# The two chains of a QR in an eight-core kernel: operand forms, waits and order of the updates

### Which function is being tuned?

```python
def _rotation(cond, W, b):
    v = jax.nn.silu(cond) @ W.T + b
    iu, ju = jnp.triu_indices(D, k=1)
    A = jnp.zeros((cond.shape[0], D, D), dtype=v.dtype)
    A = A.at[:, iu, ju].set(v).at[:, ju, iu].set(-v)
    return expm(A)
U, _ = jnp.linalg.qr(P)          # P: 288 x 64
R = _rotation(cond, W, b)
z = jnp.einsum('btn,nd->btd', x, U)
z_rot = jnp.einsum('btd,bde->bte', z, R)
x_rot = x + jnp.einsum('btd,nd->btn', z_rot - z, U)
...
x = _L0_cond_ref(x, cond_1152, L0_cond_P, L0_cond_W, L0_cond_b)
x = _L1_cond_ref(...)            # attention, mixture of 4 experts
x = _L2_cond_ref(...)            # attention with normed q and k, MLP
x = _L3_cond_ref(...)            # attention, MLP
```

### What was edited?

ScalarE's product of the Gram factor and the norm also adds column s of A, as the activation's bias, and so waits for the update of A of the step before. VectorE's denom, signed and the Gram factor become one scalar_tensor_tensor each, with one per-partition scalar, and the last step of the multiplier becomes a plain tensor_tensor product. The wait on the norm ahead of denom and two others go. The Gram factor of the next step is made after the update of A rather than before it, and the Gram inverse after the multiplier. The exponential's first stage moves from step 27 of the loop to step 33.

```diff
--- before.py
+++ after.py
@@ -203,7 +203,7 @@
         ROT_ROUNDS = -(-RD * RD // CW)
         LAST = RD - 1
         MODS_AT = (5, 11, 17, 23, 30, 36)
-        EXPM_FROM = 27
+        EXPM_FROM = 33
         STAGES = TERMS + SCALINGS + 1
         Z_AT = tuple(range(43, 55))
         ZW = CH // 2
@@ -279,9 +279,13 @@
             for s in range(LAST):
                 act.wait_ge(g_inv, s + 1)
                 act.activation(nrm[:, s:s + 1], psG[0:RD, s % 2, 0:1], ACT.Sqrt).then_inc(n_ok, 1)
+                act.wait_ge(t_ok, s + 1)
                 act.wait_ge(n_ok, s + 1)
-                act.wait_ge(t_ok, s + 1)
-                act.activation(along[:, s:s + 1], elim[:, s:s + 1], ACT.Identity, scale=nrm[:, s:s + 1]).then_inc(tn_ok, 1)
+                if s:
+                    act.wait_ge(upd_a, s)
+                else:
+                    act.wait_ge(a_in, 16)
+                act.activation(along[:, s:s + 1], elim[:, s:s + 1], ACT.Identity, bias=A[:, s:s + 1], scale=nrm[:, s:s + 1]).then_inc(tn_ok, 1)
                 if s - 7 in MODS_AT:
                     r = MODS_AT.index(s - 7)
                     act.wait_ge(c_mm, r + 1)
@@ -333,8 +337,8 @@
             def gram_factor(s):
 
                 dve.wait_ge(g_inv, s + 1)
-                dve.wait_ge(upd_g, s + 1)
-                dve.tensor_scalar(elim[:, s:s + 1], G[:, s:s + 1], inv_g[:, s:s + 1], below[:, s:s + 1], ALU.mult, ALU.mult).then_inc(t_ok, 1)
+                dve.scalar_tensor_tensor(out=elim[:, s:s + 1], in0=G[:, s:s + 1], scalar=inv_g[:, s:s + 1], in1=below[:, s:s + 1],
+                                         op0=ALU.mult, op1=ALU.mult).then_inc(t_ok, 1)
 
             def gram_update(s):
 
@@ -358,32 +362,25 @@
                 dve.wait_ge(row_a, s + 1)
                 if s < LAST:
                     dve.tensor_scalar(minus, lead, -1.0, None, ALU.mult).then_inc(dv, 1)
-                    dve.wait_ge(n_ok, s + 1)
-                    dve.wait_ge(dv, before + 1)
-                    dve.tensor_scalar(denom, lead, minus, nrm[:, s:s + 1], ALU.max, ALU.add).then_inc(dv, 1)
                 dve.tensor_scalar(signs[:, s:s + 1], lead, 0.0, -2.0, ALU.is_ge, ALU.mult).then_inc(dv, 1)
                 if s == LAST:
                     break
-                dve.wait_ge(dv, before + 2)
+                dve.wait_ge(dv, before + 1)
+                dve.scalar_tensor_tensor(out=denom, in0=lead, scalar=minus, in1=nrm[:, s:s + 1], op0=ALU.max, op1=ALU.add).then_inc(dv, 1)
+                dve.wait_ge(dv, before + 3)
                 dve.reciprocal(inverse, denom).then_inc(dv, 1)
+                dve.wait_ge(tn_ok, s + 1)
+                dve.scalar_tensor_tensor(out=signed, in0=signs[:, s:s + 1], scalar=A[:, s:s + 1], in1=along[:, s:s + 1],
+                                         op0=ALU.mult, op1=ALU.add).then_inc(dv, 1)
+                dve.wait_ge(dv, before + 5)
+                dve.tensor_tensor(step, signed, inverse, ALU.mult).then_inc(xs, 1)
                 if s + 1 < LAST:
                     gram_inverse(s + 1)
-
-                dve.wait_ge(dv, before + 3)
-                dve.wait_ge(upd_a, s)
-                dve.scalar_tensor_tensor(out=signed, in0=signs[:, s:s + 1], scalar=1.0, in1=A[:, s:s + 1],
-                                         op0=ALU.add, op1=ALU.mult).then_inc(dv, 1)
-                dve.wait_ge(dv, before + 5)
-                dve.wait_ge(tn_ok, s + 1)
-
-                dve.tensor_scalar(step, signed, along[:, s:s + 1], inverse, ALU.add, ALU.mult).then_inc(xs, 1)
-                if s + 1 < LAST:
-                    gram_factor(s + 1)
                 dve.wait_ge(xs, s + 1)
-
                 dve.scalar_tensor_tensor(out=A[:, s + 1:RD], in0=psA[0:RD, 1:RD - s], scalar=step, in1=A[:, s + 1:RD],
                                          op0=ALU.mult, op1=ALU.add).then_inc(upd_a, 1)
                 if s + 1 < LAST:
+                    gram_factor(s + 1)
                     gram_update(s + 1)
                 if s + 1 == LAST:
 
```

### What does the profiler show before the change?

How to read it: one execution, slowest core, us unless ns; L and a number is a source line. 1 busy time by engine, 2 the same in 40 slices (tenths; PEclk the granted TensorE clock), 3 DMA queues, 4 the chain that set the end, 5 groups by cost and what they waited for, 6 DMA issues and landing times. The chain is left out here.

```text
span 1431.0 us, 20215 instructions; the slowest of 8 cores (1417.0 to 1431.0 us)
## 1 busy us (share of the span) xinstructions
PE 1193.7 (83%) x7391; PEld 778.6 (54%) x7391; DVE 835.1 (58%) x1912; ACT 628.4 (44%) x945; POOL 257.3 (18%) x183
## 2 busy tenths in 40 slices
PE   4796788999988699797997779999999659778975
PEld 2353654344434588696997645444443338755444
DVE  5787675767772744837334564747586172543634
ACT  2222425665665233232333434556666324344563
POOL 1000311010100261606001311001000030156123
PEclk9999989999998677799998877989999879978697
DMA  6532020201102042100000020202020301012130
GB/s 154 138 83 67 1 59 5 76 20 44 43 14 91 18 153 87 70 18 0 1 0 2 0 57 7 55 1 56 7 56 3 116 23 44 1 32 57 44 111 9
DMA packets 20934, 65.28 MB, mean 46 GB/s; under 512 B 6952, under 2 KB 11032, under 8 KB 18916
## 3 DMA queue, kind: packets, MB, share of 16 engines
q1 hardware_dynamic: 18532, 60.45, 15.1%
q0 software_dynamic: 2304, 3.54, 1.1%
HBM read 42.55 MB, written 0.33 MB: 30 GB/s over the span
## 5 line engine op out<-in xcount | busy, mean ns | idle before, releaser
L1051 DVE TENSOR_REDUCE a_stats<-a_psM 128x1 f32<-128x512 f32 x520 | 330.3, 683 | 122.0 <-PE a_psM L1178 92.5
L916 ACT ACTIVATE a_shared<-a_psS 128x1024 f32<-128x1024 f32 (+1 forms) x320 | 284.9, 938 | 179.9 <-PE a_psS L1204 179.0
L1693 DVE TENSOR_TENSOR g_gl<-g_g,g_gh 128x512 fp32r<-128x512 f32 (+1 forms) x99 | 86.4, 875 | 188.6 <-ACT g_g L1661 188.4
L1178 PE MATMUL a_psM<-a_kh,a_qz 64*128 64x512 f32 x469 | 172.5, 493 | 15.1 <-DVE a_stats L1051 3.9
L1218 PE MATMUL a_psO<-a_shared,a_v 128*32 128x512 f32 (+1 forms) x1280 | 168.5, 601 | 0.8 <-ACT a_shared L916 0.7
L1204 PE MATMUL a_psS<-a_qr,a_kr 55*128 55x512 f32 (+1 forms) x640 | 153.9, 430 | 8.9 <-ACT a_shared L916 3.8
L1178 PEld LDWEIGHTS a_psM<-a_kh,a_qz 64*128 64x128 f32 x469 | 71.4, 196 | 154.9 <-DVE a_stats L1051 122.5
L1204 PEld LDWEIGHTS a_psS<-a_qr,a_kr 55*128 55x128 f32 x640 | 85.1, 203 | 42.0 <-ACT a_shared L916 23.8
L1660 ACT ACTIVATE g_gh<-g_psU,f_b1e 128x512 fp32r<-128x512 f32 (+1 forms) x63 | 41.5, 659 | 122.7 <-PE g_psU L1722 122.6
L1737 PE MATMUL g_psA<-f_W2H,g_gh 128*128 128x288 f32 x234 | 72.6, 310 | 13.6 <-DVE g_gl L1693 10.0
L1737 PE MATMUL g_psA<-f_W2L,g_gh 128*128 128x288 f32 x234 | 72.1, 308 | 0.0
(11 more groups left out here) (316 smaller groups left out, 2395.6 us busy)
## 6 DMA issues: line engine op xcount, KB each, us to landing
r_wc<-in_w_cond SPq DMA_DIRECT2D x6, 1741.5 KB
f_raw<-in_w SPq DMA_DIRECT2D x5, 1728.0 KB, 8.6
f_raw<-in_w SPq DMA_DIRECT2D x6, 1296.0 KB, 11.2
room<-in_wqkv SPq DMA_DIRECT2D x3, 2304.0 KB, 9.0
a_qr<-a_qh SPq DMA_DIRECT2D x64, 72.0 KB
a_kr<-a_kh SPq DMA_DIRECT2D x64, 72.0 KB
a_qz<-a_qh SPq DMA_DIRECT2D x64, 36.0 KB
a_qr<-a_ql SPq DMA_DIRECT2D x32, 72.0 KB
```

The source lines that it names most:

```text
L916: act.activation(probs[kt % 2][:, 2 * pr:2 * pr + 2, :], psS[:, 2 * pr:2 * pr + 2, 0:QW], ACT.Exp, scale=SCALE).then_inc(ex, 1)
L1051: r = dve.tensor_reduce(mx[:, h * TPW + t, c:c + 1], ps, AX, ALU.max)
L1178: r = pe.matmul(ps, qz[n % 2][rows, h % 2, t * P:(t + 1) * P], kh[unit % 2][rows, keys], start=True, stop=True)
L1693: dve.tensor_tensor(gl[:, g % GS, :], g32[:, g % GS, :], gh[:, g % GS, :].bitcast(F32), ALU.subtract).then_inc(glow, 1)
```

### How fast was the old version?

| | before |
|---|---|
| median of 3 (us) | 1434.05 (1431.87 to 1434.66) |
| profiled execution: time / span of slowest core (us) | 1432.7 / 1431.0 |
| PE busy | 1193.7 us, 83% |
| DVE busy | 835.1 us, 58% |
| ACT busy | 628.4 us, 44% |
| 0 to 100 us: PE / DVE / ACT busy (us) | 67.2 / 71.6 / 24.6 |
| 0 to 100 us: granted clock, DMA share | 1.00, 0.58 |
| A updated in the loop, first and last start (us) | 11.5 and 140.1 |

### What was expected?

The prediction took the first 140 us to be bound by 63 dependent steps between VectorE and TensorE: 44 steps times 0.37 = 16 us, less 1 us; 1434 - 15 = 1419 us, 8 in 10 between 1411 and 1427 us.

### What happened to the run time?

New time over old: 0.9906, so faster.

The changed kernel took 1425.27 us in the median of 13 runs (1413.49 to 1430.1), the kernel before 1440.43 us in 13 runs beside it: a ratio of 0.9906, with a 95% interval of 0.9877 to 0.9934, which is 13.5 us less (0.0094 x 1440.43; 9.5 to 17.7 us by the interval). The ratio compares the executions in the chip's faster state alone, so it isn't the quotient of the two medians, which lie 15.2 us apart. The median of 1434.05 us that stands at the head of this study is that of the first three of those runs of before. The profiled execution took 1420.8 us.

A forecast was written before the change was run, and what follows sets the result against it.

The forecast's parts named there:

- The length of the new path: VectorE's minus, denom, reciprocal, signed, step before the update of A: 0.87 us in place of 1.24, 0.37 us less per step.
- The factor on the path: Three two-scalar operations, 270 ns against 133 ns each, stand ahead of the update of A; the Gram factor moves behind it.
- The steps that share TensorE: Steps 33 to 41, conditioning products with the exponential: TensorE is the limit, with no idle time, so about 2.0 us stays.
- Steps with a z product and the exponential: Steps 43 to 51 of the loop: 2.2 us expected, a loss of about 1 us over six steps.
- The exponential's start: The exponential now runs in steps 33 to 51 of the loop, stated without a gain or cost of its own.
- The strongest way to come out slower: Products want their sixth block of columns 13 us sooner; an 18 us wait gives 1437 us; chance of slower overall 0.03.
- 44 ordinary steps: Loop steps that get the shorter VectorE path in full: 44 times 0.37 = 16 us gained.
- the 0.5 us to spare: ScalarE's product, now carrying the column of A, ends about 0.5 us before VectorE wants it.

### Why was the prediction right, and where its terms were off?

**The main cause.** The kernel became about 1% faster (ratio 0.9906, interval 0.9877 to 0.9934, 13.5 us) because the QR's loop of 63 dependent steps became 14.4 us shorter: 114.3 us in place of 128.7 us from the first to the last update of A. In an ordinary step VectorE's path from the arrival of the row of A to the update of A fell from 1.24 to 0.93 us, and the step at 60 us from 2.07 to 1.75 us. The profile that the prediction started from had shown this: VectorE waits for the row, TensorE waits for the update, and each operation between them is a few tens of a microsecond of latency on one column.

**What the 0.31 us are made of.** Three parts, read at one and the same step, the 24th, which took 2.07 us before and 1.76 us after. Taking three waits that were already covered out of the kernel before brought it to 2.00 us (0.07 us, all of it between minus and denom, where the wait on the norm stood). The changed kernel with the two-scalar forms put back had 1.87 us, so 0.13 us are left for the places of two operations. By the distances from start to start, 0.06 us of them come from the Gram inverse, which no longer stands between reciprocal and signed (0.14 to 0.08 us), and 0.07 us from the Gram factor, which no longer stands between the multiplier and the update of A (0.37 to 0.30 us). The one-scalar forms give the last 0.11 us (1.87 to 1.76). Of these forms it is the multiplier's that pays, 0.11 us: its addition has moved into signed, where ScalarE's adding of A has made room; denom gains 0.07 us and signed, with its second column, loses 0.07. They don't simply add, though. Updating A ahead of the Gram factor was worth 0.05 us alone in the kernel before, because its multiplier lasted 0.27 us and hid the factor, and 0.21 us in the changed kernel, where putting the factor back in front brought that step to 1.97 us and the loop to 122.7 us. Neither "the forms did it" nor "the order did it" is the answer: the short multiplier makes the time that the order then saves.

**The length of the new path: right in kind, 0.06 us short.** The prediction made it 0.87 us out of operations of 0.13 to 0.16 us. It is 0.93 us. The one-scalar form with a second column as operand took 210 ns (denom, which reads PSUM) and 193 ns (signed), where the 133 ns had been read from a form whose scalar was a constant. So the starts after denom and after signed came 0.24 and 0.23 us later in place of some 0.17. The reciprocal, which the prediction counted in full, cost only 0.08 us, because signed doesn't need it: a second miss that hid most of the first. The gain per ordinary step was 0.31 to 0.32 us, not 0.37; over 44 steps that is 2 to 3 us less. The Trainium skill's page Perfetto Trace Analysis, section "Optimizing Scalar/DVE Operations", gives VectorE about 60 ns of data access per instruction on SBUF and 125 ns on PSUM, and a profiled latency of about twice that, which makes 120 and 250 ns as an estimate from the page. The trace is somewhat above the first for one column in SBUF without a per-partition scalar (133 to 155 ns) and far below the second for the one from PSUM: minus, which reads psA, took 148 ns. The measurement decides.

**The factor on the path: wrong.** The prediction counted three two-scalar operations ahead of the update of A, the factor among them, as if each cost its length. With nothing but the factor moved behind the update, in the kernel before, the update came only 0.06 us sooner after the multiplier, so of the factor's distance of 0.18 us no more than a third was on the path.

**The steps that share TensorE: right in kind, and off in size both ways.** The prediction gave steps with the condition's products and the exponential 2.0 us, and took them for bound by TensorE in the kernel before already. There it was not TensorE: with three waits fewer and the exponential still at step 27 they took 1.95 to 1.99 us, against 2.02 to 2.06 before (one of 2.20). The missing idle time misled: the profile shows the exponential's stage as 0.69 us long, but the next job can start 0.48 us behind it, as it does in the steps with a z product, and in these steps of the kernel before the spread of A came 0.60 to 0.65 us behind it. In the changed kernel these steps alternate between 1.85 us, which is TensorE's own work, and 2.00 us, where TensorE waits 0.15 us more for the update of G. Steps with a z product and the exponential took 2.09 us (2.2 predicted), the first of them 2.37. In them TensorE is the limit: putting the Gram factor back in front of the update, which costs ordinary steps 0.21 us, left all but the first at 2.09 to 2.12 us, and with the z products moved six steps later, the steps that then held the exponential alone fell from 2.09 to 1.70 us. The loop was then 112.8 us. With the factor back the steps with the condition's products took 1.92 to 1.96 us, much as the 1.85 and 2.00 us of the changed kernel do on average, but the spread of A then came 0.53 to 0.54 us behind the exponential's stage, so VectorE's path set them again.

**The exponential's start.** The prediction took the move from step 27 to step 33 as given. Put back to step 27, with all else as changed, the loop was 113.3 us, 1.0 us shorter, and TensorE didn't wait for the rotation, which had landed at 57.6 us, 3.8 us before TensorE came to it. This part of the change cost 1 us, close to what the prediction had put down for it.

**The strongest way to come out slower: it didn't happen.** The prediction named a wait of 18 us for the sixth block of columns. Its load was issued at 56.4 us, 7.4 us sooner than before, and TensorE used it first at 76.9 us in place of 88.5, so 11.6 us sooner. It started 0.39 us behind the spread of G, as in the steps after it: there is no wait at all.

**The sum.** 15 us were forecast: 16 from 44 ordinary steps, less 1 in the shared ones. The loop gave 14.4 us: 13.7 from the 44 ordinary steps, and the 18 shared steps gained 0.7 us in place of losing 1. Two misses partly cancel, and so the total is nearer than its terms; that much is luck. The forecast time of 1419 us was also low because it started from 1434 us, the median of three, where thirteen gave 1440; the gain is what compares. Of the loop's 14.4 us the whole time shows 13.5 us, with an interval of 9.5 to 17.7 us, so nothing that can be measured was given back after the loop.

**Does every microsecond of the loop reach the end?** From the last update of A to the end a core took 1269.5 to 1302.0 us in the profiled executions of the kernel before, the changed one and six variants. The shortest was the core with the highest mean granted clock, 0.911, and the two longest were those at 0.875 and 0.878. By kernel the eight cores' means lie between 1280.0 us (clock 0.899) and 1289.1 us (0.890). This is why the loop and the whole time can differ by several microseconds in a single comparison: with the two-scalar forms back the loop was 5.9 us longer than in the changed kernel, and yet the ratio was 0.9894 (0.9856 to 0.9932), no worse than the changed kernel's. The spans and clocks that each execution lists for its cores settle it. Over the executions that the ratios use, a core of one kernel is about 7 us longer for each 0.01 of mean clock that it has less (an estimate, a line fitted to these spans). Compared at the same clock, the cores are shorter than those of the kernel before by 14.7 us in the changed kernel (loop 14.4), 9.7 us with the two-scalar forms back (loop 8.5), 6.7 us with the factor ahead again (loop 6.0) and 1.6 us with the order alone (loop 1.4). These are estimates, good to about 1 us: the mean clock holds the loop's own share too, where it is 1.00, and the changed kernel's executions were taken at another time than those of the variants. So the loop's gain reaches the end in each of these kernels, and so do about 5 of the 5.9 us of the forms.

### What carries over to other kernels?

In a loop of dependent one-column operations, write down the start-to-start distances along the path in one step and ask of each what ends it: the operation before it, its place in the queue, or a wait of its own. An operation that stands between two others costs only what the latency of the first doesn't cover, so the worth of moving it changes once the first is made shorter, and the two changes have to be priced together. Where other engines' work rides in the same loop, add up what each step asks of them: shortening the chain moves the limit there (here 2.09 us in nine steps), and spreading that work over the steps is the next thing to gain (1.5 us here, with the z products later; together with the exponential's earlier start it was not run). Where whole times move with the granted clock, compare cores at the same clock before you say that a gain is lost.

### What did the runs show that was not expected?

- A wait that is already met isn't always free: the one on the norm, ahead of denom, which also waits for minus, cost 0.07 us in each step (0.25 to 0.18 us from minus to denom). Two others cost nothing: the starts that they stood between lay 0.14 and 0.19 us apart with them and without. The Trainium skill's page VectorE: DVE Perf Modes, section "The DRAIN you can't avoid", reports eight copies at the same time with a semaphore after each as with one at the end, "the semaphore costs nothing extra here". That is about signals behind independent copies; the wait here stood in a chain of dependent 0.15 us operations, and what it cost is what the run shows.
- The form sets the latency of a one-column operation on VectorE: 256 to 270 ns with two per-partition scalars, 193 to 210 ns with one and a second column, 133 ns with a constant and a second column, 151 ns for the plain product of two columns.
- ScalarE's product took 387 ns with a column as bias and 295 ns without. It was off the path in both cases: in the changed kernel it started at 59.74 us and ended at 60.13, and VectorE took it up at 60.67 us, the 0.5 us to spare that the prediction gave it.
- The second chain shows where TensorE is shared. In the steps with the condition's products and the exponential every other step is 0.15 us longer in the changed kernel and 0.25 us with the two-scalar forms back, and in these the spread of G comes 0.33 and 0.47 us behind that of A in place of about 0.2. No run took this wait away.
